# Weight loads of the attention units moved to GpSimd's DMA queue, and the conversion copies moved to the start of a token group

**Trace summary.** The page is one execution under the profiler, slowest core; times in us unless marked ns, Lnnn a source line. Parts: engine busy times, 40 slices in busy tenths (PEclk is TensorE's granted clock), DMA queues, the critical chain, the costliest instruction groups (busy, mean ns, idle before and its releaser), DMA issues.

```text
span 5858.4 us, 52155 instructions; the slowest of 8 cores (5748.0 to 5858.4 us)
## 1 busy us (share of the span) xinstructions
PE 4173.3 (71%) x18224; PEld 1854.8 (32%) x18224; DVE 1429.2 (24%) x2651; ACT 1747.5 (30%) x2240; POOL 434.5 (7%) x727
## 2 busy tenths in 40 slices
PE   1022387878777777887888778877888878887782
PEld 0012233333333333333333333333333333333331
DVE  2133211212221222122212241122211233023221
ACT  1011132333342333233323342233322333233330
POOL 1000000000000000000000000000000100000000
PEclk9999998999988888998999889988999989998996
DMA  5866654455556544544554556565546655573333
GB/s 77 113 103 105 128 138 126 145 150 148 144 144 150 133 130 129 141 131 130 143 160 151 156 162 163 156 151 138 143 143 137 157 136 143 160 171 133 129 113 121
DMA packets 371631, 810.02 MB, mean 138 GB/s; under 512 B 71080, under 2 KB 246440, under 8 KB 337584
## 3 DMA queue, kind: packets, MB, share of 16 engines
q0 software_dynamic: 226624, 409.01, 33.4%
q1 hardware_dynamic: 144752, 397.69, 20.8%
HBM read 930.36 MB, written 157.29 MB: 186 GB/s over the span
## 4 chain that ended last, share of the span: by engine, by line
PE 55%; ACT 17%; DMA 11%; DVE 10%; issue 5%; DVEq 1%; ACTq 0%; SPq 0%
PE f_y L979 26%; PE f_h L918 22%; DMA w1ring<-w1c 7%; ACT L116 7%; ACT f_h L116 2%; DMA ln_x<-xfh 2%; PE a_kv L637 2%; PE a_kv L632 2%; DVE accf L116 2%; ACT a_bnt L116 1%; DVE ln_stg L116 1%; ACT a_bnp L116 1%; DMA o_x<-xown 1%; DVE a_bph L116 1%; DVE a_bth L116 1%
## 5 line engine op out<-in xcount | busy, mean ns | idle before, releaser
L918 PE MATMUL f_h<-f_xn,w1ring 128*128 128x512 bf16 x8192 | 1992.7, 403 | 948.0 <-ACT f_h L116 744.0
L979 PE MATMUL f_y<-f_w,f_h 128*128 128x512 bf16 x8192 | 1783.2, 380 | 51.9 <-DVE accf L116 51.9
L918 PEld LDWEIGHTS f_h<-f_xn,w1ring 128*128 128x128 bf16 x8192 | 820.1, 103 | 2107.8 <-issue 1307.1
L116 ACT ACT_TABLE_LOAD x432 | 554.3, 1283 | 3114.0 <-PE f_h L918 1580.9
L979 PEld LDWEIGHTS f_y<-f_w,f_h 128*128 128x128 bf16 x8192 | 800.8, 98 | 1027.7 <-issue 69.5
L116 ACT ACTIVATE f_h<-f_h,b_s 128x512 bf16<-128x512 f32 x1024 | 703.7, 687 | 763.4 <-PE f_h L918 737.6
L845 POOL DMA_DIRECT2D f_w<-w2c x512 | 281.4, 706 | 3615.0 <-PE f_y L979 3506.2
L116 DVE SCALAR_TENSOR_TENSOR accf<-f_y,se_tm,accf 128x512 bf16<-128x512 f32 x224 | 168.2, 751 | 1290.7 <-PE f_y L979 1270.1
L116 DVE TENSOR_SCALAR a_tA<-a_bnp 128x512 f32<-128x512 f32 x64 | 27.6, 431 | 1679.3 <-ACT a_bnt L116 1679.3
L413 PE MATMUL ln_tr<-ident_s,ln_xn 128*128 128x128 f32 x256 | 62.1, 424 | 392.3 <-DVE ln_xn L116 392.3
L116 DVE TENSOR_TENSOR_SCAN a_cb<-a_p,carries,consts 128x512 f32<-128x512 f32 x256 | 328.6, 1284 | 27.6 <-DVE a_p L116 1.4
(11 more groups left out here) (69 smaller groups left out, 1427.6 us busy)
## 6 DMA issues: line engine op xcount, KB each, us to landing
f_w<-w2c POOLq DMA_DIRECT2D x512, 512.0 KB, 6.3
w1ring<-w1c SPq DMA_DIRECT2D x256, 1024.0 KB, 7.5
w1c<-w POOLq DMA_DIRECT2D x64, 1024.0 KB, 33.5
w2c<-w POOLq DMA_DIRECT2D x128, 512.0 KB, 14.2
f_xn<-xnscr SPq DMA_DIRECT2D x32, 1024.0 KB, 9.0
a_wk<-wkc SPq DMA_DIRECT2D x64, 256.0 KB, 6.5
a_wv<-wvc SPq DMA_DIRECT2D x64, 256.0 KB, 6.7
ln_x<-xfh SPq DMA_DIRECT2D x16, 512.0 KB, 5.7
```

The costliest lines, as they stand in the source:

```text
L116: ins = fn(*a, **k)
L918: ins = t.matmul(hps[ctg % NHPS][:, 0:FCH], w1ring[:, slot * KT * W1CO + kt * W1CO + ct * P: slot * KT * W1CO + kt * W1CO + (ct + 1) * P], ...
L979: ins = t.matmul(yps[tt][:, 0:MMW], hsb[:, kc * FCH + tt * P: kc * FCH + (tt + 1) * P], w2ring[:, slot * KCG * MMW + k2 * MMW: slot * KCG ...
```

**Old kernel.**

| what | value |
|---|---|
| time, median of 2 runs | 6100.6 us (5791.14 to 6410.05) |
| the profiled execution | 5859.93 us, span 5858.4 us |
| cores of the profiled execution | 5748.0 to 5858.4 us |
| PE busy | 4173.3 us, 71% |
| ACT busy | 1747.5 us, 30% |
| DVE busy | 1429.2 us, 24% |
| POOL busy | 434.5 us, 7% |
| GpSimd's DMA queue (q0) | 409.01 MB, 33.4% of 16 engines |
| SyncE's DMA queue (q1) | 397.69 MB, 20.8% of 16 engines |

**Task.**

```python
def attn(x, Wk, Wv, Wo, gate, freqs):            # 16 heads of 64
    k_real = (x @ Wk).reshape(B, T, H, D)
    v = (x @ Wv).reshape(B, T, H, D)
    k = exp(1j * k_real * 10.0)
    rotors = exp(1j * t * freqs)
    # each: real(cumsum(v * binder, time) * probe) / sqrt(t + 1)
    out = step(v, rotors, conj(rotors)) * g_pos \
        + step(v, conj(roll(k, 1)), k) * g_assoc
    return out.reshape(B, T, H * D) @ Wo

def ffn(x, gate_w, w1, b1, w2, b2):              # 8 experts, 1024 -> 4096 -> 1024
    probs = softmax(x @ gate_w); idx = argmax(probs); w = max(probs)
    for e in range(8):                           # every expert for every token
        y = gelu(x @ w1[e] + b1[e]) @ w2[e] + b2[e]
        out += where(idx == e, w, 0) * y
    return out

xn = layernorm(x)
return x + attn(xn) + ffn(xn)
```

**Change tried.** The Wk, Wv and Wo loads go from SyncE's queue to GpSimd's, each on a semaphore of its own. The four conversion copies per group, and the wait for TensorE ahead of them, move from the end of the group's code to the start of it, behind the issue of the group's first eight w2 loads. The first four copies are so issued one group earlier. Nothing of the arithmetic changes.

```diff
@@ au_chtile
-                @block.sync
-                def _(y, ci=ci, j=j, gj=gj):
-                    wy.need(y, tok_cast_kv)
+                @block.gpsimd
+                def _(g, ci=ci, j=j, gj=gj):
+                    wg.need(g, tok_cast_kv)
                     if gj >= 1:
                         pci, pjj = (gj - 1) // KT, (gj - 1) % KT
-                        wy.need(y, tok_t_kv[(pci, pjj)])
-                    tok_y_wk[(ci, j)] = D["ywk0"].inc(y.dma_start(
+                        wg.need(g, tok_t_kv[(pci, pjj)])
+                    tok_y_wk[(ci, j)] = D["gwk"].inc(g.dma_start(
                         bass.AP(wkb, 0, [[KT * P, P], [1, KT * P]]),
                         bass.AP(wkc, j * P * KT * P, [[KT * P, P], [1, KT * P]])))
-                    tok_y_wv[(ci, j)] = D["ywv0"].inc(y.dma_start(
+                    tok_y_wv[(ci, j)] = D["gwv"].inc(g.dma_start(
                         bass.AP(wvb, 0, [[KT * P, P], [1, KT * P]]),
                         bass.AP(wvc, j * P * KT * P, [[KT * P, P], [1, KT * P]])))
@@ au_wo
-                @block.sync
+                @block.gpsimd
                 def _(y, ci=ci, hh=hh):
-                    wy.need(y, tok_cast_kv)
+                    wg.need(y, tok_cast_kv)
...
-                    tok_g_wo[ci] = D["ywo"].inc(y.dma_start(
+                    tok_g_wo[ci] = D["gwo"].inc(y.dma_start(
@@ the loop over groups
                 emit_w2_pieces(e, 0, gpc[0])
+                @block.gpsimd
+                def _(g):
+                    wg.need(g, T.tok)
+                emit_cast_pieces(4)
 
                 @block.sync
                 def _(y, e=e, c=c, sl=sl, gi=gi):
...
                     au_tick()
 
-                @block.gpsimd
-                def _(g):
-                    wg.need(g, T.tok)
-                emit_cast_pieces(4)
-
             emit_attn_units(len(attn_units))
```

More of the change, by code:

```diff
@@ L196, in build_program @@
                "yxnf0", "yxnf1", "yout0", "yout1",
-               "gsetup", "ywk0", "ywk1", "ywv0", "ywv1", "ywo",
+               "gsetup", "gwk", "gwv", "gwo",
                "gp0", "gp1", "gp2", "gp3", "gp4", "gp5", "gp6", "gp7",
@@ L751, in au_wo @@
                 kind, c = chunks[ci]
-                @block.sync
+                @block.gpsimd
                 def _(y, ci=ci, hh=hh):
-                    wy.need(y, tok_cast_kv)
+                    wg.need(y, tok_cast_kv)
                     if hh == 0 and (ci - 1, 1, ATT - 1) in tok_t_wo:
-                        wy.need(y, tok_t_wo[(ci - 1, 1, ATT - 1)])
+                        wg.need(y, tok_t_wo[(ci - 1, 1, ATT - 1)])
                     if hh == 1:
-                        wy.need(y, tok_t_wo[(ci, 0, ATT - 1)])
-                    tok_g_wo[ci] = D["ywo"].inc(y.dma_start(
+                        wg.need(y, tok_t_wo[(ci, 0, ATT - 1)])
+                    tok_g_wo[ci] = D["gwo"].inc(y.dma_start(
                         bass.AP(wob, 0, [[KT * MMW, P], [1, KT * MMW]]),
```

**Effect.** The edit cost 8.3% of the run time.

The kernel became slower: the ratio to the kernel before is 1.0827, 95% interval 1.0787 to 1.0866. The profiled execution took 6312.65 us, its slowest core 6311.1 us.

A forecast was written before the change was run, and what follows sets the result against it. TensorE was taken to bound the change's stage, waiting whenever a load is late. From 5860 us, plus 456 and 56 us of new waits, minus 50 us returned, the forecast was about 6320 us, 8 in 10 between 6070 and 6620.

The forecast's parts named there:

- The load would land about 43 us into the group: Group start: the first Wk/Wv load, behind four copies on GpSimd's queue, lands about 43 us into the group.
- 24 groups would wait 19 us on average, 456 us: First projection unit of some 24 groups: TensorE newly stands 35, 27, 11 or 3 us by block, 456 us in all.
- Seven units behind the first down-projection half, 8 us each, 56 us: Units after the first down-projection half: loads follow late-issued w2 loads; seven waits of 8 us, 56 us.
- 50 us back from shorter waits for w1ring: TensorE's w1ring waits, 194.6 us: next group's w2 loads move ahead of the copies, so they might lose 50 us.
- The other side, small loads that do not queue behind the copies: GpSimd's queue: small loads would not queue behind copies, w1ring waits shrink, about 5700 us; faster given 0.06.

**Why the prediction was right.**

**The main cause.** The slowdown came from the queue order: the group's first Wk/Wv load was put on GpSimd's DMA queue, where it waits behind four conversion copies. TensorE, which runs its work in order, waited 455.8 us for Wk/Wv where it had waited for none, in a span that grew by 6311.1 - 5858.4 = 452.7 us; the ratio is 1.0827. With the loads moved alone the kernel was 1.0949 times as long as before; with the copies moved alone it was 1.0008 times, no difference. With the copies issued behind the unit's load, on the same queue, core 0 waited 109.6 us in place of 433.0 us. With the first load issued ahead of the copies the wait on the slowest core fell to 90.5 us and two runs took 5928 and 5966 us, against 6268 to 6313 us for the changed kernel. A load of Wk issued at 1888.08 us, just behind two pairs of copies, landed 38.8 us later, while the last of these copies took 37.8 us; and the more bytes the copies ahead of a load held, the later its unit started.

The Trainium skill, page "DMA: Bandwidth & Descriptors", section "Queues, rings and completion order", says of SyncE's and ScalarE's queues that each DMA engine consumes their descriptors in ring order, and of queues in general that an engine takes turns between those it has work for. The trace agrees, and shows it on GpSimd's queue too: behind the copies a 256 KB load took 38.8 us, and 1 MB loads on SyncE's queue took 14.6 us in the same stretch.

**The load would land about 43 us into the group: right for the middle case.** The figure came from w2 loads that took 42.6 us in that place before, behind two copies of w1 and two of w2. In a group of the changed kernel with the same four copies, at 1882.92 us, the load was issued 5 us in and landed 44 us in. It is not the same in every group, which the prediction did not see: the first units that waited started 26 to 32 us into the group where the four copies were all of w2, which are half the size, and 53 to 72 us into it where they were all of w1.

**24 groups would wait 19 us on average, 456 us: nearly right, 407.6 us.** The prediction had waits of 35, 27, 11 and 3 us for a first unit behind block one, two, three and four. On the slowest core 22 groups have copies and such a unit: four behind block one waited 33.4 us on average, eight behind block two 27.9 us, five behind block three 10.1 us, and five behind block four nothing, 18.5 us in the mean of all. The averages come out although the single waits do not: 14 of them, between 15.2 and 64.2 us, hold 404.8 us, and the rest is two waits of 1.1 and 1.6 us. The large and the small copies even out, and that the landing time was read behind two of each is luck. That an expert's first group could stall longer was named and given no price; such groups hold the two longest waits, 50.8 and 64.2 us, behind four copies of w1 and, in the longest, a load issued late because the w2 loads ahead of it wait for extra copies.

**Seven units behind the first down-projection half, 8 us each, 56 us: nearly right.** There were eight, of 5.5 to 8.9 us, 48.2 us in all.

**50 us back from shorter waits for w1ring, the ring with the pieces of w1: not borne out.** The prediction expected them because the next group's w2 loads move ahead of the copies. On the slowest cores the waits fell from 194.6 to 143.2 us, but those are two different cores; over all eight the average went from 140.9 to 131.7 us, 9 us. With the copies moved alone, which takes the w2 loads out from behind them, the waits did not fall at all (154.2 us on average over four cores, 126.8 us on the same cores before). With the loads moved alone, where the w2 loads stay behind the copies, they fell to 61.3 us. So what shortens these waits is not the move of the w2 loads; that w1 loads land while TensorE stands for Wk/Wv would fit, but no run shows it.

**The other side, small loads that do not queue behind the copies: refuted** by the 38.8 us above. The forecast of 6320 us is 1.079 times the 5860 us it started from, and the measured ratio is 1.0827. It comes this close because the waits for Wk/Wv were forecast 56 us too high and the return some 41 us too high as well, which nearly cancels.

**What stays open.** With the first load ahead of the copies the kernel still takes longer than before (5928 and 5966 us against 5802 to 5840 us). In one profiled execution of each, the span is 105.5 us longer on the average of the eight cores. The waits for Wk/Wv are 75.8 us of it, and those for w1ring rose from 140.9 to 174.8 us, 33.9 us; together that is 109.7 us, the whole difference, and TensorE's busy time did not rise (4184.8 before, 4175.5 us, on the six cores whose records are complete in both). Why the waits for w1ring are longer in that kernel was not told apart.

**What to carry to other kernels.**

Before moving a load to another queue, list what that queue holds ahead of it at that moment and how long it takes to land; a load that is issued on time may still land with the last of the bulk copies. Small loads that gate the busiest engine belong on a queue without bulk work, or ahead of it in program order. A median time to landing hides this: over the whole trace that of Wk fell from 6.5 to 3.9 us while the few loads right behind a group's copies, which took up to 55.9 us, cost most of the 8% that were lost.

**What the runs showed of the hardware that was not expected.**

Loads issued by GpSimd were not late as such; over the changed kernel half of the Wk loads landed within 3.9 us:

```profile
a_wk<-wkc POOLq DMA_DIRECT2D x64, 256.0 KB, 3.9
```

The kernel before had 6.5 us on SyncE's queue, where other loads stood ahead of them, so the two medians do not compare the queues themselves.

A wait also slows what follows: eight Wk matmuls took 3.57 us right after a wait of 29.39 us, as they did after one of 5.56 us, and 1.89 us in a unit that had not waited. Busy times and granted clock (PEclk) of three stretches of the changed kernel, around the group shown above:

```profile
core 3: us, PE busy (x) PEld busy (x) DVE busy (x) ACT busy (x) POOL busy (x), PEclk, DMA share, GB/s
...
1855.00:1883.00 28.00, 27.70 (x129) 12.61 (x130) 2.26 (x4) 0.00 (x0) 3.69 (x7) 1.00 0.44 150
1883.00:1927.00 44.00, 14.22 (x65) 5.92 (x63) 0.90 (x2) 8.06 (x10) 4.87 (x7) 0.71 0.86 143
1927.00:1995.00 68.00, 50.53 (x207) 20.96 (x208) 12.23 (x22) 33.45 (x42) 0.00 (x0) 0.86 0.34 114
```

The granted clock is full (2.4 GHz) in the busy half before, 0.71 on average over the stretch with the wait, so part of that stretch was granted the lower level (1.2 GHz), and 0.86 in the stretch behind. Over the slowest cores of the two kernels the busy time of the Wk and Wv matmuls rose from 121.0 + 120.9 to 157.5 + 131.2 us, 46.8 us, which went on top of the waits; that of the up-projection fell by 1992.7 - 1963.3 = 29.4 us, so that TensorE's in all rose by 20.4 us.
